# A symmetric 4096x4096 similarity computed block by block: blocks on and under the diagonal only, with their transposes made by 32x32 turns and plain transfers

**Profiler page.** The page is one execution under the profiler, slowest core; times in us unless marked ns, Lnnn a source line. Parts: engine busy times, 40 slices in busy tenths (PEclk is TensorE's granted clock), DMA queues, the critical chain, the costliest instruction groups (busy, mean ns, idle before and its releaser), DMA issues.

```text
span 527.2 us, 6352 instructions; the slowest of 8 cores (524.9 to 527.2 us)
## 1 busy us (share of the span) xinstructions
PE 516.4 (98%) x2520; PEld 232.9 (44%) x2520; DVE 433.2 (82%) x379; ACT 448.7 (85%) x418; POOL 42.6 (8%) x38
## 2 busy tenths in 40 slices
PE   7999999999999999999999999999999999999996
PEld 6484334444444444444466334444444444444444
DVE  3769858979997999979558938979999799979825
ACT  2349988999999999999947988999999999999944
POOL 3107500000000000000004800000000000000001
PEclk8989999999999999999999999999999999999999
DMA  8201100000000000000000200000000000000000
GB/s 216 76 1 30 41 1 1 0 1 0 1 0 2 1 1 0 0 1 0 2 1 17 54 0 1 1 1 1 1 0 1 0 1 0 1 1 1 1 0 21
DMA packets 5181, 6.33 MB, mean 12 GB/s; under 512 B 1248, under 2 KB 3616, under 8 KB 5152
## 3 DMA queue, kind: packets, MB, share of 16 engines
q1 hardware_dynamic: 5152, 5.93, 4.3%
HBM read 3.83 MB, written 0.26 MB: 8 GB/s over the span
## 4 chain that ended last, share of the span: by engine, by line
PE 95%; DVE 1%; DMA 1%; ACT 1%; issue 0%; SPq 0%
PE PS L910 26%; PE PS L894 22%; PE PS L895 21%; PE PS L924 17%; PE PS L780 2%; PE PS L821 2%; PE PS L744 2%; PE PS L829 1%; DMA consts<-in_constants_dram 1%; PE PS L952 1%; DVE X L669 1%; PE PS L845 1%; PE PS L945 0%; PE PS L756 0%; SPq L297 0%
## 5 line engine op out<-in xcount | busy, mean ns | idle before, releaser
L438 ACT ACTIVATE R<-PS 128x1024 f32<-128x1024 f32 x256 | 250.5, 1052 | 26.0 <-PE PS L895 26.0
L894 PE MATMUL PS<-XS 128*128 128x512 f16 x512 | 194.4, 380 | 0.3
L447 ACT ACTIVATE P<-R 128x2048 f32<-128x2048 f32 x100 | 194.2, 1945 | 0.0
L895 PE MATMUL PS<-XR,XS 128*128 128x512 f16 x512 | 194.0, 379 | 0.0
L650 DVE TENSOR_TENSOR Pl<-P,Ph 128x2048 f16<-128x2048 f32 x78 | 178.8, 2292 | 2.7
L646 DVE CAST Ph<-P 128x2048 f16<-128x2048 f32 x78 | 95.2, 1221 | 38.9 <-ACT P L447 37.7
L910 PE MATMUL PS<-Ph,TS 128*128 128x512 f16 x312 | 118.2, 379 | 0.0
L910 PE MATMUL PS<-Pl,TS 128*128 128x512 f16 x312 | 118.2, 379 | 0.0
L924 PE MATMUL PS<-P,TW 128*64 128x512 f32 x400 | 95.1, 603 | 0.0
L894 PEld LDWEIGHTS PS<-XS 128*128 128x128 f16 x512 | 50.0, 98 | 91.6 <-ACT R L438 18.4
L895 PEld LDWEIGHTS PS<-XR,XS 128*128 128x128 f16 x512 | 50.1, 98 | 53.9
(11 more groups left out here) (111 smaller groups left out, 197.3 us busy)
## 6 DMA issues: line engine op xcount, KB each, us to landing
strips<-in_strips_dram SPq DMA_DIRECT2D x3, 512.0 KB, 11.1
XR<-XS SPq DMA_DIRECT2D x20, 64.0 KB, 2.0
X<-in_x_dram SPq DMA_DIRECT2D x4, 256.0 KB, 4.0
strips<-in_strips_dram SPq DMA_DIRECT2D x1, 640.0 KB, 8.8
XS<-XR SPq DMA_DIRECT2D x8, 64.0 KB, 1.9
out_dram<-X SPq DMA_DIRECT2D x4, 64.0 KB, 2.0
placed<-in_placed_dram SPq DMA_DIRECT2D x1, 224.5 KB, 9.9
consts<-in_constants_dram SPq DMA_DIRECT2D x1, 213.0 KB, 6.1
```

Of the source, the lines that this page charges most:

```text
L438: nc.scalar.activation(Rr[step % R_SLOTS][:, e * 2 * BANK:(e + 1) * 2 * BANK], PS[:, bank:bank + 2, :].rearrange("p z n -> p (z n)"), ACT. ...
L447: nc.scalar.activation(Pp[step % P_SLOTS], Rr[step % R_SLOTS], ACT.Square).then_inc(sq_done, 1)
L894: mm(PS[:, bank, :], keys, XS[:, queries], start=True, stop=False)
L895: ins = mm(PS[:, bank, :], keys, XR[:, queries], start=False, stop=True)
```

**Starting point.**

| what | value |
|---|---|
| time, median of 3 runs | 529.35 us (528.58 to 529.7) |
| profiled execution's own time | 528.98 us |
| its span on the slowest core | 527.2 us (cores: 524.9 to 527.2 us) |
| TensorE busy | 516.4 us, 98% of the span |
| ScalarE busy | 448.7 us, 85% |
| VectorE busy | 433.2 us, 82% |
| the chain that ended last | PE 95%, DVE 1%, DMA 1%, ACT 1% |
| DMA, mean over the span | 12 GB/s, 6.33 MB in all |
| VectorE's add of sums to the image (L669) | 32 of 749 ns |

**Reference program.**

```python
def _L1_conv_ref(x, W):
    GAMMA = 2.0
    EPS = 1e-12
    B, H, Wd, C = x.shape
    hw = H * Wd                                      # 4096 tokens
    t = jnp.einsum('bhwc,cd->bhwd', x, W).reshape(B, hw, C)
    xf = x.reshape(B, hw, C)
    inv_norm = jax.lax.rsqrt(jnp.maximum(jnp.sum(xf * xf, axis=-1, keepdims=True), EPS))
    xn = xf * inv_norm
    sim = jnp.einsum('bic,bjc->bij', xn, xn)         # symmetric in i and j
    sim = jnp.power(jax.nn.relu(sim), GAMMA)
    y = jnp.einsum('bij,bjc->bic', sim, t)
    return y.reshape(B, H, Wd, C)
...
x = x + _L1_conv_ref(_gn(x), L1_conv_W)
x = x + _L2_conv_ref(_gn(x), L2_conv_W)
```

**Modification.** Of the 64 blocks of 512 keys by 512 queries in a layer only the 36 on and under the diagonal are computed: 8 on it and 28 under it. They are taken in column pairs of two groups of queries. A block under the diagonal serves twice: its squares weigh the values of its keys for its queries, as before, and, transposed, those of its queries for its keys. For the transpose VectorE turns the 32x32 squares of the fp32 block in one instruction (`turn_quads`), four transfers of 256 KB each from SBUF to SBUF put the four quarters of partitions in place, and TensorE sums the turned block two steps later (`turned_sums`). The sums of the turned blocks that belong to groups outside the column pair go to two PSUM banks of their own; VectorE adds each of these 12 partial sums to the image. All weighted sums are fp32 products (the "whole" kind); the splitting of squares and of values is gone. ScalarE squares the 28 blocks under the diagonal, VectorE the 8 on it. The similarities run three steps ahead instead of four, through two pairs of banks instead of three. The input tile `strips` now lies in the storage of the turned blocks.

```diff
 STEP_TILES = 4
-STEPS = TILES // STEP_TILES
 GROUPS = T // BANK
-LSTEPS = GROUPS * STEPS
 PCOLS = STEP_TILES * BANK
-AHEAD = 4
-R_SLOTS, P_SLOTS, H_SLOTS = 4, 4, 4
-PAIRS = (0, 2, 6)
-
-
-
-
-LAST_WHOLE = 4
-FIRST_DVE_SQUARES = (0, 1, 3)
-VALUE_STEPS = (2, 4)
-
-
-def is_whole(step):
-    return step < STEPS or step % (STEPS // HALVES) == STEPS // HALVES - 1 or step >= LSTEPS - LAST_WHOLE
+COLUMNS = 2
+QUAD = 32
+QUADS = 128 // QUAD
+
+
+def blocks_in_order():
+
+    order = []
+    for g in range(0, GROUPS, COLUMNS):
+        own = range(g, g + COLUMNS)
+        inner = [(a, q) for a in own for q in own if q <= a]
+        inner.sort(key=lambda block: (g > 0 and block[0] == block[1], block[1]))
+        order += inner + [(a, q) for a in range(g + COLUMNS, GROUPS) for q in own]
+    return order
+
+
+BLOCKS = blocks_in_order()
+STEPS = len(BLOCKS)
+TURNED = [step for step, (a, g) in enumerate(BLOCKS) if a != g]
+AHEAD = 3
+TURN_LAG = 2
+R_SLOTS, P_SLOTS, Q_SLOTS, TURN_SLOTS = 3, 4, 3, 4
+PAIRS = (0, 2)
+Y_BANKS, Z_BANKS = (4, 5), (6, 7)
+PARTIALS = [(g, a) for g in range(0, GROUPS, COLUMNS) for a in range(g + COLUMNS, GROUPS)]
...
+def sum_order():
+
+    order = []
+    for step in range(STEPS + TURN_LAG):
+        if is_turned(step - TURN_LAG):
+            a, g = BLOCKS[step - TURN_LAG]
+            n = partial_of(step - TURN_LAG)
+            order.append(("turned", step - TURN_LAG, ("y", a) if n is None else ("z", n)))
+        if step < STEPS:
+            order.append(("direct", step, ("y", BLOCKS[step][1])))
+    return order
...
+        Pq = [sb(f"Pq{i}", [128, PCOLS])[:] for i in range(Q_SLOTS)]
+        turned_P = sb("turned_P", [128, TURN_SLOTS, PCOLS])
+        Pt = [turned_P[:, i, :] for i in range(TURN_SLOTS)]
...
+                for step in TURNED:
+                    n = nth_turned(layer, step)
+                    slot = n % TURN_SLOTS
+                    if n >= TURN_SLOTS:
+                        sp.wait_ge(turned_used, n - TURN_SLOTS + 1)
+                    sp.wait_ge(quads_turned, n + 1)
+                    for q in range(QUADS):
+                        sp.dma_start(Pt[slot][:, q * BANK:(q + 1) * BANK],
+                                     Pq[n % Q_SLOTS][q * QUAD:(q + 1) * QUAD, :].rearrange("r (b n) -> r b n", b=QUADS)
+                                     ).then_inc(turned[slot], 16)
...
-                def part_hi(step):
-                    at = layer * LSTEPS + step
+                def turn_quads(step):
+                    at, n = layer * STEPS + step, nth_turned(layer, step)
                     wait_squared(dve, layer, step)
-                    if at >= H_SLOTS:
-                        dve.wait_ge(pv_done, at - H_SLOTS + 1)
-                    nc.vector.tensor_copy(Ph[step % H_SLOTS], Pp[step % P_SLOTS]).then_inc(ph_done, 1)
-
-                def part_lo(step):
-                    dve.wait_ge(ph_done, steps_done(is_whole, layer, step, others=True))
-                    nc.vector.tensor_tensor(Pl[step % H_SLOTS], Pp[step % P_SLOTS], Ph[step % H_SLOTS],
-                                            ALU.subtract).then_inc(pl_ready, 1)
+                    if n >= Q_SLOTS:
+                        wait_turned(dve, n - Q_SLOTS)
+                    nc.vector.transpose(
+                        Pq[n % Q_SLOTS].rearrange("p (b j k r) -> p k j b r", b=QUADS, j=STEP_TILES, k=STEP_TILES),
+                        Pp[at % P_SLOTS].rearrange("p (k j r b) -> p k j b r", k=STEP_TILES, j=STEP_TILES, b=QUADS)
+                    ).then_inc(quads_turned, 1)
 
                 def whole_square(step):
-                    at = layer * LSTEPS + step
+                    at = layer * STEPS + step
                     dve.wait_ge(relu_done, at * 2 + 2)
                     if at >= P_SLOTS:
-                        wait_weights_used(dve, *divmod(at - P_SLOTS, LSTEPS))
-                    relu = Rr[step % R_SLOTS]
-                    nc.vector.tensor_tensor(Pp[step % P_SLOTS], relu, relu, ALU.mult).then_inc(whole_ready, 1)
-
-                def epilogue(group, part):
-
+                        wait_weights_used(dve, *divmod(at - P_SLOTS, STEPS))
+                    relu = Rr[at % R_SLOTS]
+                    nc.vector.tensor_tensor(Pp[at % P_SLOTS], relu, relu, ALU.mult).then_inc(whole_ready, 1)
...
+                def add_to_image(group, bank, freed, part):
+
+                    nonlocal added
                     rows, cols = half_of(group // CHUNKS), chunk(group % CHUNKS)
-                    at = layer * GROUPS + group
-                    if part == 0:
-                        dve.wait_ge(pv_done, (at + 1) * STEPS)
-                    else:
-                        dve.wait_ge(epi_step, at + 1)
-                    nc.vector.scalar_tensor_tensor(
-                        out=X[rows, cols], in0=PS[part * C:(part + 1) * C, 4 + group % 2, :],
-                        scalar=y_unscale[rows, layer:layer + 1], in1=X[rows, cols], op0=ALU.mult,
-                        op1=ALU.add).then_inc(y_used if part else epi_step, 1)
+                    dve.wait_ge(x_added, added)
+                    ins = nc.vector.scalar_tensor_tensor(
+                        out=X[rows, cols], in0=PS[part * C:(part + 1) * C, bank, :],
+                        scalar=y_unscale[rows, layer:layer + 1], in1=X[rows, cols], op0=ALU.mult, op1=ALU.add)
+                    ins.then_inc(x_added, 1)
+                    added += 1
+                    if part:
+                        dve.wait_ge(x_added, added)
+                        dve.sem_inc(freed, 1)
...
+                    for to in EMPTIED[step]:
+                        group = group_of(to)
+                        if to[0] == "z":
+                            add_partial(to[1])
+                        else:
+                            add_sums(group)
+                        if group >= CHUNKS and LAST_ADDED[group] == to:
+                            dve.wait_ge(x_added, added)
+                            ins = statistics(group - CHUNKS)
...
+                def turned_sums(step):
+
+                    a, g = BLOCKS[step]
+                    n, partial = nth_turned(layer, step), partial_of(step)
+                    to = ("y", a) if partial is None else ("z", partial)
+                    bank = Y_BANKS[a % len(Y_BANKS)] if partial is None else Z_BANKS[partial % len(Z_BANKS)]
+                    wait_turned(pe, n)
+                    wait_bank("turned", step, to)
+                    first, last = FIRST_SUM[to] == ("turned", step), LAST_SUM[to] == ("turned", step)
+                    for jj in range(STEP_TILES):
+                        half, tile = values_of(g, jj)
+                        keys = Pt[n % TURN_SLOTS].rearrange("p (q j k r) -> p j k q r", q=QUADS, j=STEP_TILES, r=QUAD)[:, jj]
+                        rows = half_of(jj % 2)
+                        ins = mm(PS[rows, bank, :].rearrange("p (k q r) -> p k q r", q=QUADS, r=QUAD), TW[:, half, tile, :],
+                                 keys, start=(first and jj < 2), stop=(last and jj >= STEP_TILES - 2))
+                    ins.then_inc(turned_used, 1)
+
+                for step in range(STEPS + TURN_LAG):
+                    for similar in range(0 if step == 0 else step + AHEAD, min(step + AHEAD + 1, STEPS)):
                         similarities(similar)
-                    if is_whole(step):
-                        whole_weighted_sums(step)
-                    else:
+                    if is_turned(step - TURN_LAG):
+                        turned_sums(step - TURN_LAG)
+                    if step < STEPS:
                         weighted_sums(step)
+                pe.wait_ge(z_used, (layer + 1) * len(PARTIALS))
```

More of the change, by code:

```diff
@@ L70, in squared_by_dve, with is_turned, turned_before @@
+BLOCKS = blocks_in_order()
[7 more added lines that the diff above has]
+PARTIALS = [(g, a) for g in range(0, GROUPS, COLUMNS) for a in range(g + COLUMNS, GROUPS)]
+def is_turned(step):
+    return 0 <= step < STEPS and BLOCKS[step][0] != BLOCKS[step][1]
+def turned_before(step):
+    return sum(k < step for k in TURNED)
 def squared_by_dve(step):
-    group, p = divmod(step, STEPS)
@@ L72, in squared_by_dve, with partial_of @@
-    if group == 0:
-        return step in FIRST_DVE_SQUARES + (STEPS - 1,)
-    return is_whole(step) and step < LSTEPS - LAST_WHOLE and (p == STEPS - 1 or group % 2 == 1)
+    return not is_turned(step)
 def steps_done(kind, layer, step, others=False):
-    return sum((kind(i) != others) * (layer + (i <= step)) for i in range(LSTEPS))
+    return sum((kind(i) != others) * (layer + (i <= step)) for i in range(STEPS))
+def partial_of(step):
+    a, g = BLOCKS[step]
+    first = g - g % COLUMNS
+    return PARTIALS.index((first, a)) if a >= first + COLUMNS else None
@@ new lines, in sum_order @@
+def sum_order():
[8 more added lines that the diff above has]
+    return order
+SUMS = sum_order()
+FIRST_SUM = {to: (kind, step) for kind, step, to in reversed(SUMS)}
```

(144 more changed lines are left out.)

5 lines of the change are left out of this document (1 added, 4 removed).

**After the run.** The edit saved 12.7% of the run time.

| what | before | after |
|---|---|---|
| time, median | 529.53 us (528.58 to 529.74) | 461.87 us (461.68 to 462.25) |
| ratio | 1 | 0.8726, 95% interval 0.8711 to 0.8741 |
| span of the profiled execution, slowest core | 527.2 us | 459.6 us |

The changed kernel is 67.7 us faster. (In three executions of the experiments four of the eight cores show a granted clock of 0.81 to 0.89 and the time is longer; the ratios leave these out.) Part 1 and four lines of part 2 of its page follow: busy time, share of the span and instructions of each engine, then tenths in 40 equal slices.

A forecast was written before the change was run, and what follows sets the result against it. TensorE was taken to bound the kernel: 217 us a layer falls to 178 us, 39 us less, about 7 us given back, so 64 us gained over two layers, 465 us; with something for transfers 468 us, range 446 to 510 us.

The forecast's parts named there:

- TensorE sets the time, before and after: Where the change acts, TensorE's matmuls one after another set the time, 217 us a layer before the change.
- A layer needs 32 similarity steps of 1.83 us and 64 sums of 1.87 us, 178 us: TensorE's work in each layer, with some four of 36 similarities made before the first sum: 39 us less than before.
- where the prediction gave 4 us: Waits in each layer on the longer chain through VectorE and the transfers: about 4 us given back.
- 3 us a layer go back at its start, where the third block needs queries that come by a transfer: Start of each layer: the third block already needs transferred queries, which gives back about 3 us.
- VectorE's turn at 2.5 us, near the limit at double: Turn on VectorE, priced like its pass over an fp32 block: room at 2.5 us with 0.75 us adds.
- 1 MB a block takes 4.4 us at 237 GB/s, under the 5.6 us of a step: Transfers of turned blocks, 28 MB a layer at the input loads' rate: under a step, but not by much.
- The 130 GB/s of the way to the slower side: Rival: transfers at 130 GB/s take 8 us a block, at least 224 us a layer, kernel some 545 us; slower 0.11.
- The 3 us that the prediction added for transfers that read only 32 partitions at a time: Transfers of turned blocks: reading only 32 partitions at a time costs something, moving the forecast from 465 to 468 us.

**Why the prediction was right.**

The main cause of the gain is that TensorE, which set the time before, makes 28 of 64 steps' similarities less in each layer. Where these products alone were put back into the changed kernel, it took 553.9 us instead of 461.9 us; by the ratios to the kernel before they are worth 91 us. Against that stands the price of making every weighted sum in fp32: that part alone, in the kernel before, took 549.5 us instead of 530.3 us, 19 us more. 91 - 19 = 72 us; the measured gain is 67.7 us. The 4 us between are the rest of smaller terms of both signs, such as sums that are cheaper behind another sum and new waits at the ends of the layers; the runs did not split them further.

The prediction (468 us, 446 to 510 us) took the same way, and its steps held as follows. A direct sum weighs a block as it was made, a turned sum its transpose.

- **TensorE sets the time, before and after.** Right. In the middle of a layer it has no idle time, and the time there did not follow VectorE (a plain copy of 1.23 us for the turn of 4.04 us: TensorE as full as before, the kernel 7.8 us faster, at the ends of the layers only) nor the transfers (left out: ratio to before 0.8714 instead of 0.8726, within the intervals).
- **A layer needs 32 similarity steps of 1.83 us and 64 sums of 1.87 us, 178 us.** Four us too much. Where a direct sum follows a turned sum at once, the second takes 1.72 us; with 28 such pairs the sum is 174 us. From the first sum to the last product a layer took 217.4 us before (50.62 to 268.1 us) and 179.1 us after (54.70 to 233.8 us), so about 5 us of waits lie in between, where the prediction gave 4 us. 3.9 us of them are at the end: TensorE idles 2.27 us for VectorE's squares, and its next two sums then take 5.2 us instead of 3.6 us. Two waits of 0.58 us for the first squares and the first turned block make up the rest. This is the slowest core; on others, whose clock did not fall behind the wait at the end, the layer took 176.3 to 177.2 us.
- **3 us a layer go back at its start, where the third block needs queries that come by a transfer.** Right in kind, too small: from the first similarity to the first sum it is 14.2 us instead of 9.2 us, 5 us more. 3.88 us are idle time, and in the 4 us behind it the granted clock was 0.50. With these queries sent first the start took 8.8 us, so the wait and what followed from it are the cause. But not all of it could be won back: the kernel gained only 3.0 us in both layers, because TensorE then waited 2.32 us for the first turned block's transfers, with a clock of 0.57 behind it.
- **VectorE's turn at 2.5 us, near the limit at double.** The price was wrong, 4.04 us, and there was less room than the prediction said. With 40 adds of 0.75 us and 8 squares of 2.46 us in a layer of 178 us, VectorE is full at (178 - 30 - 20) / 28 = 4.6 us a turn, an estimate from the times before; double the price, 5 us, would have been over the limit and not near it. That the turn stayed 0.5 us under it was luck. VectorE was busy for 88 of 100 us in the middle of a layer, and the turn cost time only at the ends of the layers.
- **1 MB a block takes 4.4 us at 237 GB/s, under the 5.6 us of a step.** Right: in the middle of a layer 178 GB/s at a DMA share of 0.76 is 234 GB/s at full share, and a 256 KB transfer landed 4.7 us after its issue. The 130 GB/s of the way to the slower side, for which the prediction gave no row, did not come. The 3 us that the prediction added for transfers that read only 32 partitions at a time were not needed: leaving all transfers out changed nothing that can be measured.

So the 6 us between 468 and 461.9 us are these 3 us, and the paired sums (2 x 4 us), less the larger give-back at start and end (2 x 3 us), with 1 us outside the two layers. That the prediction came so close is in part luck: misses of 11 us one way and of 6 us the other partly cancelled.

The Trainium skill, "SBUF — State Buffer", in the section on the DMA port swizzle, says that 32 partitions from 0 on reach only 8 of 16 DMA ports, with 189 GB/s measured for such a transfer of 1 MiB. The trace does not show the four transfers of a block, one for each quarter of the partitions, together held to that: slices of the span have up to 233 GB/s. The same section of the Trainium skill says that SBUF accesses which cross into a new 16-byte line each time are slower. The turn reads its fp32 block in steps of four elements, and took 4.04 us where VectorE's square of the same shape took 2.4 us; no run parted the stride from the turning, so the cause of the price stays open.

**What to carry to other kernels.**

Where one engine is full, count its instructions before and after by the durations of the trace, and check the other engines only for whether they fit into its new step; work that fits costs little (here turns that take VectorE 158 us longer than copies cost 8 us, at the ends of the layers, and 56 MB of transfers nothing that could be measured). For an instruction whose price is unknown, work out the price at which its engine would be full: here it was 4.6 us, the guess was 2.5 us and the measured 4.04 us, so the forecast survived a miss of 60% by a small margin. A new order of blocks has to be read at the start and end of its loop: there the waits are, a lower clock can follow them, and taking one away may uncover the next.

**What was not expected of the hardware.**

- A turn of 32x32 squares of a 128x2048 fp32 block, read in steps of four elements, took 4.04 us; a plain fp32 copy of the same block took 1.23 us and the square of such a block, as a product, 2.4 us.
- Transfers of 178 GB/s within SBUF changed neither the turn (4043 ns with them, 4046 ns without) nor TensorE's rate (443 and 444 products in 100 us).
- An idle time of TensorE could cost more than itself. Behind waits of 3.9 us its granted clock fell on all eight cores in both layers; behind 3.88 us it was 0.50, and the similarity products that followed came every 0.43 us instead of every 0.22 us. Behind waits of 2.0 to 2.3 us it fell at 8 of 16 layer ends (eight cores, two layers) of one execution of the changed kernel, with nearly the same waits on both sides (2.29 us without a fall, 2.20 us with one); what decides it, no run here shows.
